# Expert weights read in place by TensorE at a register address, and the first bias by a matmul

### Which function is being tuned?

```python
def ffn(x, Wr, br, W1, b1, W2, b2):              # 8 experts, 128 -> 512 -> 128
    probs = softmax(x @ Wr + br)
    e = argmax(probs)                             # one expert per token
    h = gelu(x @ W1[e] + b1[e])                   # exact GELU
    return (h @ W2[e] + b2[e]) * max(probs)

def attn(x):                                      # 8 heads of 16
    q, k, v, g = x @ Wq.T, x @ Wk.T, x @ Wv.T, x @ Wg.T
    q, k = rope(q), rope(k)
    o = (scale * q @ (k.T @ v) + sum(v)) / (scale * q @ sum(k) + seq_len)   # per head
    o = o + depthwise_conv5(v, lepe_w) + lepe_b
    return (o * g) @ Wo.T

x = x + 0.5 * ffn(ln(x)); x = x + attn(ln(x)); x = x + 0.5 * ffn(ln(x))
```

### Which lines change?

TensorE loads the tile's expert number into a register, once before the first layer and once before the second, and addresses the table of all experts with it; the ring of weights, its transfers and its copies are gone. The first layer's bias is put into the accumulator by one bfloat16 matmul of 512 columns, from a table of three bfloat16 parts of each expert's and chunk's bias and a 0/1 matrix of the tile, and one GELU of 512 columns follows in place of four of 128. VectorE makes the 0/1 matrix with four more small operations when it places a group. The core of the diff:

```diff
@@ -74,6 +74,11 @@
     f[:, C_PART] = -(part >= 1).astype(np.float32)
     f[:, C_PART + 1] = -(part >= 2).astype(np.float32)
     f[:, C_PART + 2] = np.where(part < 3, expert, -1)
+    part1, chunk = np.arange(P) // (EXPERTS * HC), np.arange(P) // EXPERTS % HC
+    f[:, C_PART1] = -(part1 >= 1).astype(np.float32)
+    f[:, C_PART1 + 1] = -(part1 >= 2).astype(np.float32)
+    for c in range(HC):
+        f[:, C_PART1 + 2 + c] = np.where((part1 < 3) & (chunk == c), expert, -1)
     h = np.zeros((P, 3 * P), np.float16)
     h[:, 0:P] = np.eye(P)
     h[:, P:2 * P] = np.triu(np.ones((P, P)), 1)
...
@@ -104,12 +109,10 @@
         wattn = sb("wattn", [P, 6, P])
         lepe = sb("lepe", [P, TAPS + 1])
         w1f, w2f = sb("w1f", [P, EXPERTS, HIDDEN]), sb("w2f", [P, EXPERTS, HIDDEN])
-        b1 = sb("b1", [P, EXPERTS, HC])
-        bf, bres = sb("bf", [P, D]), sb("bres", [P, D])
-        bhi, bias = sb("bhi", [P, D], BF16), sb("bias", [P, D], BF16)
-
-        rows32 = sb("rows32", [P, EXPERTS, ROW])
-        table = rows32[:, :, 0:WCOLS // 2].bitcast(F16)
+        bf, bres = sb("bf", [P, 2, D]), sb("bres", [P, 2, D])
+        bhi, bias = sb("bhi", [P, 2, D], BF16), sb("bias", [P, 2, D], BF16)
+
+        table = sb("table", [P, EXPERTS, WCOLS], F16)
         zeros = sb("zeros", [P, 2 * D], F16)
 
         bn, mv = sb("bn", [P, GT, 6]), sb("mv", [P, GT, 2])
...
@@ -130,10 +133,9 @@
         over, owner = sb("over", [P, GTILES, EXPERTS]), sb("owner", [P, GTILES])
         expert = sb("expert", [P, NT], I32)
         isrow = sb("isrow", [P, NT], F16)
+        isrow1 = sb("isrow1", [P, HC, NT], F16)
         ones1 = sb("ones1", [P, EXPERTS])
 
-        ring32 = sb("ring32", [P, TURN, ROW])
-        ringW = ring32[:, :, 0:WCOLS // 2].bitcast(F16)
         ringX, ringT = sb("ringX", [P, TURN, 2 * D], F16), sb("ringT", [P, RING, 2 * P], F16)
         act = sb("act", [P, RING, HIDDEN])
         acth, actl = sb("acth", [P, RING, HIDDEN], F16), sb("actl", [P, RING, HIDDEN], F16)
...
@@ -256,45 +256,22 @@
                 sp.dma_start(ringX[:, q * RING:(q + 1) * RING, :],
                              sorted_x[bass.ds(row, RING * P), :].rearrange("(t p) d -> p t d", p=P)).then_inc(x_landed[q], 16)
 
-            def load_weights(f, i, s):
-                if s in COPIED:
-                    return
-                tile = i * TURN + s
-                e = sp.value_load(expert[0:1, bass.ds(tile, 1)], min_val=0, max_val=EXPERTS - 1)
-                if later(f, i):
-                    sp.wait_ge(y_ready, f * NT + i * TURN + (s + 1 - TURN))
-                sp.dma_start(ring32[:, s, :], rows32[:, bass.ds(e, 1), :]).then_inc(w_landed[s], 16)
-
             def turn(f, i):
-                for s in range(TURN):
-                    if s % RING == 0:
-                        load_tile_rows(f, i, s // RING)
-                    load_weights(f, i, s)
+                for q in range(2):
+                    load_tile_rows(f, i, q)
 
             def first_turn(f):
 
-                sp.wait_ge(expert_ready, GROUPS * f + 1)
-                for s in range(RING):
-                    load_weights(f, 0, s)
                 sp.wait_ge(sorted_done[0], 16 * GT * (f + 1))
                 for q in range(2):
                     load_tile_rows(f, 0, q)
-                for s in range(RING, TURN):
-                    load_weights(f, 0, s)
...
@@ -399,12 +376,7 @@
                 sc.wait_ge(hid_ready, n + 1)
                 if later(f, i) or s >= RING:
                     sc.wait_ge(actl_ready, n + (1 - RING))
-                b = ring32[:, s, WCOLS // 2:]
-                for c in range(HC):
-                    own = slice(c * P, (c + 1) * P)
-                    last = nc.scalar.activation(act[:, s % RING, own], bank[s % RING][:, own], ACT.Gelu, scale=1.0 / WSCALE,
-                                                bias=b[:, c:c + 1])
-                last.then_inc(gelu_ready, 1)
+                nc.scalar.activation(act[:, s % RING, :], bank[s % RING][:], ACT.Gelu, scale=1.0 / WSCALE).then_inc(gelu_ready, 1)
 
             def y_copy(f, i, s):
 
...
@@ -490,11 +462,11 @@
 
 
             sc.wait_ge(bias_zeroed, 1)
-            sc.dma_start(bf[0:3 * EXPERTS], b2_in).then_inc(bias_loaded, 16)
-            sc.dma_start(b1[:], b1_in).then_inc(b1_loaded, 16)
+            sc.dma_start(bf[0:3 * EXPERTS, 0, :], b2_in).then_inc(bias_loaded, 16)
+            sc.dma_start(bf[0:3 * EXPERTS * HC, 1, :], b1_in).then_inc(bias_loaded, 16)
             sc.wait_ge(pool_set, 1)
 
-            sc.wait_ge(bias_loaded, 16)
+            sc.wait_ge(bias_loaded, 32)
             nc.scalar.activation(bf[:], bf[:], ACT.Copy, scale=WSCALE).then_inc(bias_step, 1)
             sc.wait_ge(bias_step, 1)
             nc.scalar.copy(bhi[:], bf[:]).then_inc(bias_step, 1)
...
@@ -633,14 +605,20 @@
                 link(nc.vector.tensor_reduce(owner[:], over[:], X, ALU.add))
                 nc.vector.tensor_scalar(expert[:, own], owner[:], float(EXPERTS - 1), None, ALU.min).then_inc(expert_ready, 1)
                 nc.vector.tensor_scalar(isrow[:, own], owner[:], float(EXPERTS - 1), cf[:, C_PART + 2:C_PART + 3],
-                                        ALU.min, ALU.is_equal).then_inc(isrow_ready, 1)
+                                        ALU.min, ALU.is_equal)
+                for c in range(HC):
+                    last = nc.vector.tensor_scalar(isrow1[:, c, own], owner[:], float(EXPERTS - 1),
+                                                   cf[:, C_PART1 + 2 + c:C_PART1 + 3 + c], ALU.min, ALU.is_equal)
+                last.then_inc(isrow_ready, 1)
 
             def bias_rest(part, out):
 
                 v.wait_ge(bias_step, 2 * part + 2)
                 of = bf if part == 0 else bres
-                return nc.vector.scalar_tensor_tensor(out=out[:], in0=bhi[:], scalar=cf[:, C_PART + part:C_PART + part + 1],
-                                                      in1=of[:], op0=ALU.mult, op1=ALU.add)
+                for b, at in enumerate((C_PART, C_PART1)):
+                    last = nc.vector.scalar_tensor_tensor(out=out[:, b, :], in0=bhi[:, b, :], scalar=cf[:, at + part:at + part + 1],
+                                                          in1=of[:, b, :], op0=ALU.mult, op1=ALU.add)
+                return last
 
             def low_halves(weights, high, high_done, h, own):
 
...
@@ -658,29 +636,9 @@
                 v.wait_ge(acth_ready, n + 1)
                 nc.vector.tensor_tensor(actl[:, r, :], act[:, r, :], acth[:, r, :], ALU.subtract).then_inc(actl_ready, 1)
 
-            def copy_weights(f, i, s):
-
-                e = v.value_load(expert[0:1, bass.ds(i * TURN + s, 1)], min_val=0, max_val=EXPERTS - 1)
-                if later(f, i):
-                    v.wait_ge(y_ready, f * NT + i * TURN + (s + 1 - TURN))
-                nc.vector.tensor_copy(ringW[:, s, :], table[:, bass.ds(e, 1), :])
-                nc.vector.tensor_copy(ring32[:, s, WCOLS // 2:], rows32[:, bass.ds(e, 1), WCOLS // 2:]).then_inc(w_copied, 1)
-
-            def copies(f, i, s, last=False):
-
-                if s + RING in COPIED:
-                    copy_weights(f, i, s + RING)
-                elif s + RING - TURN in COPIED and not last:
-                    copy_weights(f, i + 1, s + RING - TURN)
-
             def experts(f):
 
-                v.wait_ge(expert_ready, GROUPS * f + 1)
-                if f == 0:
-                    v.wait_ge(low_pool, 1)
-                copy_weights(f, 0, COPIED[0])
                 for s in range(TURN):
-                    copies(f, 0, s)
                     act_split(f, 0, s)
                     if s == 1 and f == 1:
                         split(NORM[f, 1], f, 1)
...
@@ -907,37 +860,42 @@
                     last = nc.tensor.transpose(xt[:, k * P:(k + 1) * P], ringX[:, s, k * D:(k + 1) * D], ident16)
                 last.then_inc(tile_turned, 1)
 
+            def weights_of(e):
+
+                return table[:, bass.ds(e, 1), :].rearrange("p e w -> p (e w)")
+
             def hidden(f, i, s):
 
+                e = pe.value_load(expert[0:1, bass.ds(i * TURN + s, 1)], min_val=0, max_val=EXPERTS - 1)
                 n = f * NT + i * TURN + s
-                if s in COPIED:
-                    k = len(COPIED)
-                    pe.wait_ge(w_copied, f * (k * TURNS) + i * k + (COPIED.index(s) + 1))
-                else:
-                    pe.wait_ge(w_landed[s], f * (16 * TURNS) + i * 16 + 16)
                 pe.wait_ge(tileT_ready, n + 1)
                 if later(f, i) or s >= RING:
                     pe.wait_ge(gelu_ready, n + (1 - RING))
-                hb, w, r = bank[s % RING], ringW[:, s, :], s % RING
+                hb, w, r = bank[s % RING], weights_of(e), s % RING
                 xh, xl = ringT[:, r, 0:P], ringT[:, r, P:2 * P]
+                tile = isrow1[:, :, bass.ds(i * TURN + s, 1)].to_broadcast([P, HC, P])
```

(38 more changed lines are left out.)

### Where does the old version spend its time?

One profiled execution on the slowest core, in us unless ns is written; L12 is line 12 of the kernel. 1 busy time (PEld: TensorE's weight loads), 2 busy tenths in 40 slices (PEclk: granted clock), 3 DMA queues, 4 the chain that ended last, 5 costly groups with the idle time before them and its releaser, 6 DMA issues. The chain is left out here.

```text
span 271.1 us, 6258 instructions
## 1 busy us (share of the span) xinstructions
PE 176.2 (65%) x2020; PEld 153.3 (57%) x2020; DVE 192.0 (71%) x509; ACT 151.0 (56%) x466; POOL 84.6 (31%) x79
## 2 busy tenths in 40 slices
PE   0252601999999838991496589744696979998100
PEld 0251600899888738670394379533595959897100
DVE  0888971588877786587959877875698766777431
ACT  4792601997898868353513232322975868898300
POOL 3033977400028400182004022570005600760271
PEclk9999999999999977997579955975999989999855
DMA  6999255497889801010000000426056758892152
GB/s 188 343 325 325 81 204 199 165 326 257 299 289 298 264 2 33 29 48 29 0 4 0 0 0 0 150 81 224 24 215 218 250 193 291 305 321 83 46 156 59
DMA packets 38363, 42.86 MB, mean 158 GB/s; under 512 B 3244, under 2 KB 30916, under 8 KB 38340
## 3 DMA queue, kind: packets, MB, share of 16 engines
q1 hardware_dynamic: 28112, 34.42, 37.1%
q0 software_dynamic: 2048, 4.20, 5.5%
q10 hardware_dynamic: 8180, 3.96, 4.8%
HBM read 12.47 MB, written 9.04 MB: 79 GB/s over the span
## 5 line engine op out<-in xcount | busy, mean ns | idle before, releaser
L405 ACT ACTIVATE act<-bank,ring 128x128 f32<-128x128 f32 x240 | 70.4, 408 | 12.0 <-ACT ybuf L415 9.5
L337 POOL DMA_INDIRECT yback<-sorted_y,pos x32 | 35.3, 1103 | 87.1 <-DMA sorted_y<-ybuf 78.6
L327 POOL DMA_INDIRECT sorted_x<-xs,pos x32 | 37.1, 1160 | 43.9 <-issue 43.9
L926 PE MATMUL bank<-ringT,ring 128*128 128x128 f16 x240 | 47.2, 231 | 0.4 <-DVE ring L667 0.4
L927 PE MATMUL bank<-ringT,ring 128*128 128x128 f16 x240 | 47.1, 230 | 0.0
L928 PE MATMUL bank<-ringT,ring 128*128 128x128 f16 x240 | 46.9, 230 | 0.0
L944 PE MATMUL bank<-ring,actl 128*128 128x128 f16 x240 | 44.4, 223 | 0.0
L943 PE MATMUL bank<-ring,acth 128*128 128x128 f16 x240 | 44.4, 222 | 0.0
L942 PE MATMUL bank<-ring,acth 128*128 128x128 f16 x240 | 44.4, 222 | 0.0
L657 DVE CAST acth<-act 128x512 f16<-128x512 f32 x60 | 25.7, 429 | 25.0 <-ACT act L405 23.9
L659 DVE TENSOR_TENSOR actl<-act,acth 128x512 f16<-128x512 f32 x60 | 41.7, 695 | 2.1
(11 more groups left out here) (117 smaller groups left out, 354.5 us busy)
## 6 DMA issues: line engine op xcount, KB each, us to landing
ring<-rows SPq DMA_DIRECT2D x40, 514.0 KB, 3.3
ringX<-sorted_x SPq DMA_DIRECT2D x20, 192.0 KB
sorted_y<-ybuf ACTq DMA_DIRECT2D x20, 192.0 KB, 2.3
w1f<-w_in SPq DMA_DIRECT2D x2, 1024.0 KB, 8.5
w2f<-w_in SPq DMA_DIRECT2D x4, 512.0 KB, 7.7
sorted_x<-zeros SPq DMA_DIRECT2D x2, 960.0 KB, 10.3
x<-x_in SPq DMA_DIRECT2D x2, 512.0 KB, 4.2
out<-x SPq DMA_DIRECT2D x8, 128.0 KB, 2.0
```

Of the source, the lines that this page charges most:

```text
L327: nc.gpsimd.indirect_dma_start(out=sorted_x, out_offset=bass.IndirectOffsetOnAxis(ap=pos[g][:, t:t + 1], axis=0), in_=xs[g][:, t, :], in_o ...
L337: nc.gpsimd.indirect_dma_start(out=yback[g][:, t, :], out_offset=None, in_=sorted_y[0:(g + 1) * GTILES * P, :], in_offset=bass.IndirectOff ...
L405: last = nc.scalar.activation(act[:, s % RING, own], bank[s % RING][:, own], ACT.Gelu, scale=1.0 / WSCALE, bias=b[:, c:c + 1])
L926: nc.tensor.matmul(o, hi, xh, start=(c == 0), stop=False, skip_group_check=True)
```

### How long did it take before?

| | |
|---|---|
| median of 3 runs | 274.38 us (273.07 to 274.53) |
| the profiled execution's span | 271.1 us |
| PE (TensorE matmuls) busy | 176.2 us, 65% |
| PEld (weight loads) busy | 153.3 us, 57% |
| DVE (VectorE) busy | 192.0 us, 71% |
| ACT (ScalarE) busy | 151.0 us, 56% |
| POOL (GpSimd) busy | 84.6 us, 31% |
| instructions | 6258 |

### Did it help?

The kernel now needs 43.7% more time.

The changed kernel took 392.94 us (median of 4 runs, 392.54 to 393.76) against 274.45 us of the kernel before beside it, a ratio of 1.4372 with a 95% interval of 1.4302 to 1.4441: 118.5 us slower, far outside the predicted 264 to 315 us. Beside the experiments the kernel before took 273.94 us (270.85 to 275.35) in the first set of runs and 275.42 us in the second, so a difference of a few us between two experiments is not resolved.

What follows compares the result with a forecast made beforehand. TensorE and ScalarE were taken as nearly equal limits, the tile staying near 1.74 us before loads. To 274.4 us it added 12 (about 50 tiles at +0.25 us) and took off 3, giving 283 us, range 264 to 315.

Steps and rivals of the forecast that it cites:

- the direction: Whole kernel: the change was predicted to make it slower, chance 0.62, against 0.31 for faster and 0.07 for within 0.5%.
- the two register loads: TensorE's stream, twice a tile: loads and register-addressed operands, priced from VectorE's 0.24 us and partly hidden, add about 0.25 us.
- the array's work: TensorE, dense expert stretch: 27 matmuls at 0.055 us plus 0.22 us for the added one make 1.71 us a tile.
- the GELU at 0.6 us: ScalarE, each tile: one GELU of an estimated 0.6 us replaces four taking 1.2 us, giving some 0.6 us of slack.
- some 3 us: Both stages: shorter start and drain, and transfers with less to contend with, return about 3 us.
- past 310 us: TensorE's sequencer: if each register address needs its own instruction, issue sets the pace and time passes 310 us; no chance given.
- the length of the path: Expert stages: about 50 tiles lie on the path, group waits covering the others, so the added tile time makes +12 us.
- The way to the other side: TensorE's sequencer runs ahead and hides both loads: tile 1.65 us, kernel 267 us; no own chance, faster overall 0.31.

### Why was the prediction wrong?

The prediction said 283 us, 264 to 315; the kernel took 392.94 us. It had the direction, and failed in its term for what TensorE's own instruction stream would carry: the computed addresses stood in no term, and the two register loads at 0.25 us a tile, where they cost 0.84.

**The main cause.** TensorE's own instruction stream became the limit of a tile: 16 instructions that compute operand addresses and two register loads stand between its matmuls. With the experts fixed at build time, so that both are gone and all else of the change stays, the kernel took 268.5 us; with the address computations and no load a tile, the tile's number made by arithmetic instead, 323.54 us (+55.0); with one load a tile beside the computations 347.84 us (+24.3); with both loads, as changed, 392.94 us (+45.1). These three add up to the 124.4 us between fixed experts and the changed kernel. The order matters: both loads with only two of the 16 addresses computed made +34.7 us, the computations without loads +55.0 us, and the last 34.7 us of the 124.4 come only when both are there.

**Where the loss per tile went.** In the dense stretch from 60 to 90 us, from the matmuls counted there:

| kernel | us a tile | clock | time, us |
|---|---|---|---|
| before | 1.74 | 1.00 | 274.45 |
| changed, experts fixed | 1.71 | 1.00 | 268.5 |
| changed, one expert's addresses kept in registers | 1.71 | 1.00 | 269.33 |
| changed, two loads, two computed addresses | 2.55 | 1.00 | 303.2 |
| before, two loads and two computed addresses added | 2.57 | 1.00 | 311.48 |
| changed, 16 computed addresses, no load | 2.95 | 1.00 | 323.54 |
| changed, 16 computed addresses, one load | 3.33 | 1.00 | 347.84 |
| changed | 4.14 | 0.90 | 392.94 |

**Right: the array's work.** The prediction put the matmuls of a tile at 1.71 us with the added one, and the GELU at 0.6 us in place of 1.2. Measured with the experts fixed: 1.71 us a tile, a GELU of 0.597 us. The Trainium skill, "TensorE: Matmul & The Clock Gate", section "Wait — 56ns, not 53.3ns?", gives 56 ns between full-clock matmuls of 128 columns; the trace with fixed experts agrees, with starts 0.22, 0.28 and 0.33 us into the tile. Lifting ScalarE's load, the transfers and the copies, which the prediction counted as some 3 us beside a tile that stays near 1.74 us, gave 1.8% with the experts fixed (ratio 0.9823, 0.9715 to 0.9931), some 5 us with an interval of 2 to 8.

**Wrong in size: the register load.** The prediction found no row that prices a load on TensorE, took from VectorE's copy at a register address the 0.24 us that it stood behind issue, and made +0.25 us a tile of two loads. The trace of the kernel before had the load itself, in the instructions of VectorE's sequencer from 60 to 90 us:

```profile
L663 DVEq FUSED_REGOPS  x12: 65/142/190, 61.7 to 88.2; - x12
L663 DVEq TENSOR_LOAD <-expert x6: 300/308/311, 61.8 to 87.8; - x6
L663 DVEq SEQ_ASSERT  x6: 23/23/23, 62.3 to 88.4; - x6
L666 DVEq FUSED_REGOPS  x6: 65/65/65, 62.4 to 88.5; - x6
L666 DVE COPY ring<-rows x6: 693/694/695, 62.5 to 88.6; 128x2048 f16 x6
```

The first of these loads starts at 61.8 us and its copy at 62.5 us, so the chain is some 0.7 us long there, and the 0.24 us was only what of it the engine's other work did not cover. On TensorE the load is 0.30 us too, with register operations of 0.15 us and a check behind it, and the array finishes the matmuls ahead of it meanwhile: two loads cost 0.84 us a tile where little else was in the way, over three times the term. Added to the kernel before, ring and all, with one operand of each layer addressed by them, two loads a tile took it to 311.48 us, so this term is 37.5 us there.

**Wrong: the address computations were no term of the sum.** The prediction named them only as a case "past 310 us" that widened the upper side; this is the step that cost most. The same rows show that they could have been seen: each of VectorE's six copies has an address instruction of its own (L666). Computations and no loads cost +1.24 us a tile and +55.0 us. Of the 1.24 us, 0.2 us or more is the arithmetic that stood in for the loads, so the computations' own part, by estimate, is some 45 us, still more than the 34.7 us of both loads. A group of three matmuls with two computed addresses takes 0.24 to 0.26 us from start to start where the array needs 0.17 us, so the array waits for its stream. What does not cost is a register as operand address: with the addresses of one expert kept in registers all through, 24 register-addressed operands a tile, the kernel took 269.33 us.

**More than its parts.** Loads and computations together cost 34.7 us more than the two single runs add up to, and no term of the prediction covers that. The mean distances of starts on TensorE show where (from 60 to 90 us in the first two columns, from 60 to 120 us in the others; all from the timelines):

| from start to start, us | experts fixed | two loads, two addresses | 16 addresses, no load | 16 addresses, one load | changed |
|---|---|---|---|---|---|
| transposes to the next first layer | 0.11 | 0.60 | 0.23 | 0.97 | 0.90 |
| last matmul of the first layer to the second layer | 0.06 | 0.28 | 0.23 | 0.23 | 0.86 |
| bias matmul of the second layer to the next | 0.06 | 0.15 | 0.35 | 0.12 | 0.14 |
| three matmuls, first layer | 0.17 | 0.17 | 0.24 | 0.23 | 0.25 |
| three matmuls, second layer | 0.17 | 0.17 | 0.26 | 0.26 | 0.28 |

With few computations a load stops the array for 0.49 us ahead of the first layer and 0.22 us ahead of the second; among the 16 computations it is 0.74 us and 0.63 us. That fits a load which is partly covered by matmuls still waiting for the array, and is not covered where the computations have left none waiting; the queue itself was not measured. A smaller part goes with the clock. Only with both loads beside the computations, and gaps of about 1 us ahead of each layer, did the granted clock of this stretch fall below 1.00 (0.90, and 0.84 from 90 to 120 us); with one such gap a tile it stayed at 1.00. At the lower level, 1.2 GHz, a group of three takes 0.32 us. Against the kernel with one load less a tile loses 0.63 us at the second load, and an estimate of 0.2 us to matmuls that start further apart, some 10 us over the kernel. That the gaps bring the clock down is argued from their going together: no run held the clock up with both loads in place.

The first load's 24.3 us and the second's 45.1 us look unequal and hardly are: the run without loads had arithmetic in their place, 0.35 against 0.12 us behind the second layer's bias matmul, which makes the first load look cheap.

**Near: the length of the path.** About 50 tiles were taken to lie on it. The measured 118.5 us over the 2.40 us that a tile grew is 49 tiles; the same quotient over fixed experts is 41 with both loads and two addresses, 44 with computations and no load, and 51 for the changed kernel.

**The way to the other side** was that TensorE's sequencer would run ahead and hide both loads, for a tile of 1.65 us and 267 us. It did not; that time is the one without loads and computations (268.5 us). A tile of 1.65 us could not have come of it either: it is less than the 1.71 us that the same prediction gives the array alone, and 1.71 us is what was measured.

### What carries over to other kernels?

Count the instructions between matmuls as well as the matmuls. At 128 columns a matmul takes 0.055 us of the array; two computed operand addresses add some 0.08 us to three of them (0.17 us), and a load into a register on TensorE's stream is 0.3 us by its record and took 0.2 to 0.7 us of the array's time here. Look for the price of such instructions in the sequencer's rows of any engine that already does them. Data-dependent addresses are best resolved on a stream that has time, as the ring's transfers and copies did here, or computed once and kept for many matmuls, which was free. Work that no engine waits for is worth little to remove (some 5 us here, with the shorter GELU), and its removal must be charged with whatever it had kept off the busiest engine.

### What did the runs show of the hardware that was not expected?

- The operand address from a register is free on TensorE (492 matmuls in 30 us with it and without), the computing of one is not: three matmuls with two computed addresses take 0.24 to 0.26 us in place of 0.17.
- The busy share misleads in such a stretch: 28.0 of 30 us busy at 285 matmuls, 30.0 of 30 us at 492. The count of matmuls tells, the busy time does not.
- A register load is 0.30 us by its record, on TensorE as on VectorE. The same pair of loads cost 34.7 us in the one kernel and 37.5 us in the other, with two computed addresses a tile, but 69.4 us (392.94 - 323.54) where the stream was already behind, and there the kernel without loads still had the arithmetic in their place.
